# A DLRM tower: rounded table parts copied to PSUM by TensorE, dense features loaded transposed, and other PSUM banks for the transposes

## The diff under test

VectorE no longer subtracts the rounded part from SBUF: TensorE copies it, four chunks (512 columns) at a time, through an identity into PSUM bank 7, and VectorE subtracts from there, one part and three masks in turn. There is one such bank, so a copy waits for the subtraction before it, and in the first block each half of a pick is followed by one copy. The dense features come from DRAM already transposed, so their transposes go and ScalarE copies them into `X` by itself. The second tile's five groups go to banks 7, 6, 2, 7, 6 in place of 7, 6, 7, 6, 7, and the first tile of all uses bank 4 only. In block 0 both engines split the layer weights later, behind the copies of the second tile on ScalarE and behind two more tables' masks on VectorE. In the last block the dense part of layer 1 stands between the gram units instead of behind them.

```diff
-GROUPS = [[0, 6, 12, 18], [1, 5, 9, 13], [10, 15, 20], [11, 16, 21, 26], [22, 23, 24]]
+SPLIT_CHUNKS = 4
+PARTS = [(i, c, min(c + SPLIT_CHUNKS, CHUNKS[f])) for i, f in enumerate(KEPT) for c in range(0, CHUNKS[f], SPLIT_CHUNKS)]
+GROUPS = [[6, 12, 18], [1, 5, 9, 13], [10, 15, 20], [11, 16, 21, 26], [22, 23, 24]]
...
-TR_BANKS = [[7, 4, 7, 4, 7], [7, 6, 7, 6, 7]]
+TR_BANKS = [[7, 4, 7, 4, 7], [7, 6, 2, 7, 6]]
+TR_BANKS_FIRST = [4, 4, 4, 4, 4]
+HI_BANK = 7
...
# SyncE
+            sp.dma_start(ident[:, :], identity).then_inc(s_ident, 16)
             sp.dma_start(pick_raw[:, :, :], pick).then_inc(s_pick, 16)
...
-            sp.wait_ge(s_lo, tables_under(w1d_at, 8 * HID1))
+            sp.wait_ge(s_lo, parts_of(tables_under(w1d_at, WEIGHTS_END - w1d_at)))
...
# ScalarE
+            def dense_to_X(n):
+                act.wait_ge(s_dense[n % 2], 16 * (n // 2 + 1))
+                nc.scalar.copy(X[:, :, 0], dense_sb[:, n % 2, :])
             def dense_T_out(n):
-                act.wait_ge(s_tr_act, moved_act(2 * n + 1, 0))
                 if n >= 1:
                     act.wait_ge(s_m1, M1 * n)
-                nc.scalar.copy(dense_T_hi[:, :], X[:, :, 0]).then_inc(s_dT_hi, 1)
+                nc.scalar.copy(dense_T_hi[:, :], dense_sb[:, n % 2, :]).then_inc(s_dT_hi, 1)
...
+            act.wait_ge(s_ident, 16)
+            nc.scalar.copy(ident_r[:, :], ident[:, :]).then_inc(s_ident_r, 1)
...
                     row_numbers(PE_PAIRS + 1)
+                    groups_out(1, 0, 1, 2, 3, 4)
                     split_weights()
-                    groups_out(1, 0, 1, 2, 3, 4)
                     dense_T_out(0)
...
                     if not odd:
                         row_numbers(pair + 2)
+                    dense_to_X(n)
+                    dense_T_out(n)
                     groups_out(2 * n, 2)
...
                     y_out(n - 1)
-                    dense_T_out(n)
# VectorE
-            def split_table(i):
-                dve.wait_ge(s_hi, i + 1)
-                a, b = AT[KEPT[i]], AT[KEPT[i]] + CHUNKS[KEPT[i]]
-                minus(table_lo[0:ROWS_P, a:b], raw[i][0:ROWS_P], table_hi[0:ROWS_P, a:b]).then_inc(s_lo, 1)
+            def split_part(i, c0, c1):
+                dve.wait_ge(s_hi_copy, PARTS.index((i, c0, c1)) + 1)
+                a = AT[KEPT[i]]
+                rounded = ps[0:ROWS_P, HI_BANK, 0:(c1 - c0) * DIM].rearrange("p (c d) -> p c d", d=DIM)
+                nc.vector.tensor_tensor(table_lo[0:ROWS_P, a + c0:a + c1], raw[i][0:ROWS_P, c0:c1], rounded,
+                                        ALU.subtract).then_inc(s_lo, 1)
...
                     for j in range(NS):
-                        split_table(j)
-                        masks(0, j)
+                        parts = [part for part in PARTS if part[0] == j]
+                        for k, part in enumerate(parts):
+                            split_part(*part)
+                            masks(0, j, 3 * k, 3 * k + 3)
...
+                masks(n, NS + 1)
+                if n:
+                    dense_T_rest(n)
+                    groups_out(2 * n + 1, 1, 3)
+                masks(n, NS + 2)
                 if n == 0:
                     split_weights()
-                masks(n, NS + 1)
-                if n:
-                    groups_out(2 * n + 1, 1, 3)
-                masks(n, NS + 2)
-                if n == BLOCKS - 1:
-                    for i in range(COLS):
-                        last_fold(0, i)
-                dense_T_rest(n)
+                    dense_T_rest(n)
                 masks(n, NS + 3)
                 masks(n, NS + 4)
-            for i in range(COLS):
-                last_fold(1, i)
+            for t in range(2):
+                for i in range(COLS):
+                    last_fold(t, i)
# TensorE
+            def copy_part(k):
+                i, c0, c1 = PARTS[k]
+                a = AT[KEPT[i]]
+                pe.wait_ge(s_hi, i + 1)
+                if k:
+                    pe.wait_ge(s_lo, k)
+                nc.tensor.matmul(ps[0:ROWS_P, HI_BANK, 0:(c1 - c0) * DIM], ident_r[0:ROWS_P, 0:ROWS_P],
+                                 table_hi[0:ROWS_P, a + c0:a + c1].rearrange("p c d -> p (c d)"),
+                                 start=True, stop=True).then_inc(s_hi_copy, 1)
...
                     if n == 0:
-                        pe.wait_ge(s_lo, j + 1)
+                        pe.wait_ge(s_lo, parts_of(j + 1))
...
             def layer3(n):
+                if n + 1 < BLOCKS:
+                    wait_moved(2 * n + 3, 2)
...
+            first_row_numbers(0)
+            pe.wait_ge(s_ident_r, 1)
+            copy_part(0)
+            first_row_numbers(1)
+            copy_part(1)
+            copy_part(2)
+            copied = 3
...
-                        select(0, j)
+                        for half in range(2):
+                            while copied < parts_of(j + 1):
+                                copy_part(copied)
+                                copied += 1
+                            select(0, j, half, 2)
+                            if copied < len(PARTS):
+                                copy_part(copied)
+                                copied += 1
...
                 transposes(t + 1, 2)
+                if not more:
+                    last_dense(n, 0)
...
                 transposes(t + 1, 3)
+                if not more:
+                    last_dense(n, 1)
...
+                else:
+                    last_dense(n, 3)
...
+                if not more:
+                    pe.wait_ge(s_y, n)
+                    last_dense(n, 2)
                 for q in range(4):
                     gram(n, 3, q)
             last = BLOCKS - 1
-            last_dense(last, 0, M1)
```

More of the change, by code:

```diff
@@ L31 @@
 NL = len(GATHERED)
-assert sorted(GATHERED + [1 + f for f in KEPT]) == list(range(FEATS))
+assert sorted([0] + GATHERED + [1 + f for f in KEPT]) == list(range(FEATS))
 GROUPS_DVE = [1, 3]
@@ L90, with dlrm_kernel @@
     FOLDS += [f for f in (COLS - 1 - i, SPLIT - 1 - i) if f >= (SPLIT if f == COLS - 1 - i else 0)]
-def dlrm_kernel(nc, dense, ids, ids_kept, tables, w1, b1, w2, b2, w3, identity, pick, shifts, out):
+def dlrm_kernel(nc, dense_T, ids, ids_kept, tables, w1, b1, w2, b2, w3, identity, pick, shifts, out):
     fp32, f32r, i32 = mybir.dt.float32, mybir.dt.float32r, mybir.dt.int32
@@ L96, in dlrm_kernel @@
     ACT = mybir.ActivationFunctionType
-    dense_v = dense.rearrange("(t p) d -> t p d", p=TILE)
+    dense_T_v = dense_T.rearrange("d (n b) -> n d b", b=BLOCK)
     ids_v = ids.rearrange("(t p) f -> p t f", p=TILE)
@@ L131, in dlrm_kernel @@
         shift = sb("shift", [P, len(SHIFTS)])
+        dense_sb = sb("dense_sb", [P, 2, BLOCK])
         w3_sb = sb("w3_sb", [P, M2])
@@ L189, in dlrm_kernel @@
         first_r = at("first_r", [1 + FIRST, BLOCK], f32r, pick_at + 4 * FIRST * P + 4 * BLOCK)
-        assert 4 * FIRST * P + 8 * BLOCK <= NL * DIM * 4
+        ident_r = at("ident_r", [P, P], f32r, pick_at + 4 * FIRST * P + 8 * BLOCK)
+        assert 4 * FIRST * P + 8 * BLOCK + 4 * P <= NL * DIM * 4
         apart = at("apart", [P, ACT_CHUNKS, BLOCK], fp32, y_at)
@@ L198, in dlrm_kernel @@
         s_rows = [[sem(f"s_rows{t}_{g}") for g in range(NG)] for t in range(SLOTS)]
-        s_dense = [sem(f"s_dense{t}") for t in range(SLOTS)]
+        s_dense = [sem(f"s_dense{b}") for b in range(2)]
         s_ids = [sem(f"s_ids{b}") for b in range(ID_BUFS)]
@@ L217, in dlrm_kernel @@
         s_lo = sem("s_lo")
+        s_hi_copy = sem("s_hi_copy")
+        s_ident_r = sem("s_ident_r")
         s_w_sum = sem("s_w_sum")
@@ L250, in chunk_number, with parts_of, tr_bank @@
             return (i // NS) * ALL_CHUNKS + AT[KEPT[i % NS]] + c
+        def parts_of(n):
+            return sum(i < n for i, _, _ in PARTS)
+        def tr_bank(t, g):
+            return TR_BANKS[t % 2][g] if t else TR_BANKS_FIRST[g]
         def hot_number(i, c):
@@ L288, in group_out @@
             step = cols[1] - cols[0]
-            src = ps[:, TR_BANKS[t % 2][g], 0:len(cols) * TILE].rearrange("p (f b) -> p f b", b=TILE)
+            src = ps[:, tr_bank(t, g), 0:len(cols) * TILE].rearrange("p (f b) -> p f b", b=TILE)
             dst = tile_of_X(t)[:, :, cols[0]:cols[-1] + 1:step].rearrange("p b f -> p f b")
@@ L296, in _, with load_dense @@
         def _(sp):
-            def load_dense(t):
-                sp.dma_start(rows[:, t % SLOTS, 0, :], dense_v[t]).then_inc(s_dense[t % SLOTS], 16)
+            def load_dense(n):
+                sp.dma_start(dense_sb[:, n % 2, :], dense_T_v[n]).then_inc(s_dense[n % 2], 16)
             def load_ids(k):
@@ L323, in _ @@
             load_dense(0)
-            sp.dma_start(ident[:, :], identity).then_inc(s_ident, 16)
             for i in range(2, NS):
                 load_raw(i)
-            sp.wait_ge(s_pick_r, 1)
             load_dense(1)
@@ L332, in _ @@
             sp.dma_start(b2_sb[:, :], b2).then_inc(s_bias, 16)
```

(42 more changed lines are left out.)

## The computation

```python
e = stack([tbl_f[ids[:, f]] for f in range(26)], axis=1)
combined = concatenate([dense[:, None, :], e], axis=1)          # (2048, 27, 128)
inter = einsum('bfd,bgd->bfg', combined, combined)[:, iu, ju]   # 351 pairs
h = concatenate([dense, inter, dense], axis=1)                  # (2048, 607)
h = maximum(h @ W_top1 + b_top1, 0)                             # 512
h = maximum(h @ W_top2 + b_top2, 0)                             # 256
y = h @ W_top3
```

## The kernel as it stood

| what | before |
|---|---|
| time, median of 3 | 376.73 us (375.38 to 379.59) |
| the profiled execution: its time | 375.78 us |
| the profiled execution: its span | 374.0 us |
| busy over the span: TensorE | 343.7 us (92%) |
| busy over the span: VectorE | 302.1 us (81%) |
| busy over the span: ScalarE | 177.6 us (48%) |
| busy over the span: GpSimd | 263.8 us (71%) |
| 33.0 to 41.0 us: busy TensorE, VectorE | 6.53, 8.00 us of 8.00 |
| 47.0 to 51.5 us: busy TensorE, VectorE, ScalarE | 1.28, 3.65, 4.32 us of 4.50 |
| 51.5 to 58.0 us: granted TensorE clock | 0.56 of full |
| 111.3 to 153.6 us, one block: busy TensorE, VectorE | 41.28, 36.58 us of 42.30 |
| first fold of block 0 begins | 64.65 us |

### Its profile

The page is one execution under the profiler, slowest core; times in us unless marked ns, Lnnn a source line. Parts: engine busy times, 40 slices in busy tenths (PEclk is TensorE's granted clock), DMA queues, the critical chain, the costliest instruction groups (busy, mean ns, idle before and its releaser), DMA issues.

```text
span 374.0 us, 14497 instructions
## 1 busy us (share of the span) xinstructions
PE 343.7 (92%) x6276; PEld 312.1 (83%) x6276; DVE 302.1 (81%) x935; ACT 177.6 (48%) x293; POOL 263.8 (71%) x276
## 2 busy tenths in 40 slices
PE   2798869999989999999999999899999999999957
PEld 1797758998789978999789977799789987999746
DVE  1889788997889959998799959899589968994461
ACT  5489882444434542544534542444523543354403
POOL 5888777777777777777777777777777777777200
PEclk9999969999999999999999999999999999999999
DMA  7997653243332433243332433133332332122100
GB/s 160 257 259 195 164 126 80 56 114 85 87 87 58 105 93 90 51 106 94 85 88 59 102 102 83 51 93 93 80 107 57 85 88 80 53 56 53 31 4 0
DMA packets 20391, 34.74 MB, mean 93 GB/s; under 512 B 7651, under 2 KB 10357, under 8 KB 20328
## 3 DMA queue, kind: packets, MB, share of 16 engines
q0 software_dynamic: 8704, 17.84, 21.5%
q1 hardware_dynamic: 11624, 15.98, 14.6%
HBM read 33.79 MB, written 0.01 MB: 90 GB/s over the span
## 4 chain that ended last, share of the span: by engine, by line
PE 76%; SPq 9%; DVE 5%; DMA 3%; ACT 3%; issue 3%; ACTq 0%
PE ps L798 17%; PE ps L744 17%; PE ps L745 15%; PE ps L781 13%; PE ps L766 9%; DVE pairs L641 4%; DMA w1p<-in_b 3%; SPq L332 3%; SPq L313 2%; SPq L338 2%; PE ps L792 2%; PE ps L832 2%; ACT X L387 1%; PE ps L846 1%; DVE pairs L655 1%
## 5 line engine op out<-in xcount | busy, mean ns | idle before, releaser
L379 POOL DMA_INDIRECT rows<-in_tbl,idx x272 | 263.6, 969 | 84.9 <-issue 80.5
L609 DVE TENSOR_SCALAR onehot<-ps 125x256 fp32r<-125x256 f32 x590 | 200.7, 416 | 0.2 <-DVEq L596 0.2
L744 PE MATMUL ps<-onehot,table_hi 125*128 125x256 f32 x608 | 159.4, 298 | 6.0 <-DVE onehot L609 4.2
L745 PE MATMUL ps<-onehot,table_lo 125*128 125x256 f32 x608 | 153.3, 288 | 0.0
L744 PEld LDWEIGHTS ps<-onehot,table_hi 125*128 125x128 f32 x608 | 118.9, 196 | 12.9 <-issue 11.7
L745 PEld LDWEIGHTS ps<-onehot,table_lo 125*128 125x128 f32 x608 | 119.5, 196 | 0.0
L451 ACT COPY X<-ps 128x256 f32<-128x256 f32 x72 | 48.5, 697 | 96.9 <-PE ps L745 64.3
L781 PE MATMUL ps<-X 128*32 128x26 f32 x4096 | 58.6, 195 | 9.0 <-issue 5.9
L781 PEld LDWEIGHTS ps<-X 128*32 128x32 f32 x4096 | 46.3, 111 | 24.3 <-issue 15.2
L570 DVE COPY X<-ps 128x512 f32<-128x512 f32 x28 | 33.5, 1196 | 39.4 <-PE ps L766 39.4
L387 ACT COPY X<-ps 128x384 f32<-128x384 f32 (+1 forms) x52 | 54.6, 1055 | 13.1 <-PE ps L766 12.7
(11 more groups left out here) (60 smaller groups left out, 296.2 us busy)
## 6 DMA issues: line engine op xcount, KB each, us to landing
ids_i<-in_ids_kept SPq DMA_DIRECT2D x31, 250.0 KB
rows<-in_tbl,idx POOLq DMA_INDIRECT x272
raw<-in_tbl SPq DMA_DIRECT2D x7, 448.0 KB
raw<-in_tbl SPq DMA_DIRECT2D x2, 560.0 KB
rows<-in_dense SPq DMA_DIRECT2D x16, 64.0 KB
w1d<-in_w SPq DMA_DIRECT2D x2, 256.0 KB, 10.5
w_raw<-in_w SPq DMA_DIRECT2D x1, 512.0 KB, 14.1
w1p<-in_w SPq DMA_DIRECT2D x2, 246.0 KB
```

The costliest lines, as they stand in the source:

```text
L379: nc.gpsimd.indirect_dma_start(out=rows[:, t % SLOTS, GATHERED.index(col), :], out_offset=None, in_=tables[col - 1], in_offset=bass.Indire ...
L609: nc.vector.tensor_scalar(onehot[0:ROWS_P, q % RING, :], ps[0:ROWS_P, ID_BANKS[i // 2 % 2], half], float(c), None, ALU.is_equal).then_inc( ...
L744: nc.tensor.matmul(selected(j), table_hi[0:ROWS_P, AT[f] + c, :], hot, start=c == 0, stop=False)
L745: nc.tensor.matmul(selected(j), table_lo[0:ROWS_P, AT[f] + c, :], hot, start=False, stop=c == last_c).then_inc(s_used, 1)
```

## A guess before measuring

VectorE was taken to set the pace from 8 to 65 us, TensorE being busy 41.28 of 42.30 us in later blocks. Terms +6.5 - 3.8 - 1 + 0.5 gave about +2.3 us: likeliest 379 us, range 372 to 385.

## Timing with the edit

The kernel now needs 0.65% more time.

The changed kernel takes 379.32 us, the median of 20 executions (376.77 to 381.73), and the kernel before 376.75 us, also of 20 (374.58 to 379.59). The ratio is 1.0065 with an interval of 1.0039 to 1.0091: slower by 0.65%, some 2.5 us.

What follows compares the result with a forecast made beforehand.

Steps and rivals of the forecast that it cites:

- 6.5 us more for the tables: First block, VectorE's table splits: about 2 us more work and 7 us idle, 2.5 us of earlier waits absorbed.
- given back: the 3.8 us wait for the split weights goes: First block, ahead of fold 0: the 3.8 us wait goes, since the split weights stand behind more masks.
- The chain through the one bank: First block: a table's first copy stands behind a half pick; VectorE idles some 0.9 us a table, about 7 us over eight.
- the low clock at 51 us: First block: low clock behind TensorE's idle time at 47 to 51 us; goes if copies run ahead of VectorE.
- The rival's 371 us: First block: copies run ahead, only 2 us work added, weights' wait and low clock go; faster by over 1%: chance 0.22.
- Later blocks: Per later block two transposes go, 0.25 us, and some bank waits, against ScalarE's 0.77 us copies; 1 us saved in all.
- The dense part of the last block: Last block: the dense part costs 0.5 us among the grams, where before it ran under the folds.

## Review

### Why the prediction was right in its sum and wrong in its causes

Forecast were 379.0 us, 372 to 385, with slower by some 2.3 us as the likeliest sum; measured were 379.32 us, 2.5 us more than before. The sum came out, but several terms that make it up did not, and one move that it counted as a gain was the loss.

That the sum fits is in part luck. Forecast were 6.5 us more for the tables and 3.8 us less for the wait, so that the folds begin some 2.7 us later. In the profile they began 3.4 us later: the tables took 5.2 us more, the wait only 1.2 us less, a new wait for row numbers added 0.6 us, and VectorE's 0.9 us of waiting for TensorE ahead of the folds went. Two terms were too large by 1.3 and 2.6 us and stood against each other. The written terms add up to 2.2 us and not 2.3.

**The main cause of the measured outcome** is the new place of the weights' split in the first block: on ScalarE behind the second tile's groups, on VectorE behind 16 more masks. With that place alone put back, and the PSUM copies, the banks and the dense features kept, the ratio to the kernel before was 0.9992 (0.9960 to 1.0025), against 1.0065 (1.0039 to 1.0091) for the whole change. In the profiles VectorE's folds (they gather each sample's products for layer 1) then start at 65.8 and not 68.0 us, TensorE has work for 2.36 and not 0.51 us of the 4 us that they take, and the low clock (0.57) from 72 to 79 us does not come; the block behind it took 44.37 us in the changed kernel, 42.67 in the kernel before and 41.61 with the place put back.

How the place makes the median 2.5 us higher is shown less well than that it does. The profile of the changed kernel is its slowest execution, and the mean granted clock of its 20 executions, 0.985, is no lower than that of 51 executions of the kernel before, 0.982. Among executions with a mean clock of 0.986 the changed kernel took 379.0 us on average (11 executions) and the kernel before 376.6 and 376.9 us (8 on each of two chips). So a lower clock is not the loss of the median. The later folds, 3.4 us in the profile, are of the right size for it, but the folds of two executions of the same first block began at 68.0 and 69.7 us, so single profiles can't settle it.

**Step that failed: "given back: the 3.8 us wait for the split weights goes".** The wait only fell from 3.75 to 2.53 us, since ScalarE now makes the rounded weights after the groups. With the old place, and the tables ending as late, it is 1.17 us. What the prediction counted as its largest gain was the loss. Where the gathers are late, as with the tables split from SBUF, the new place even made this wait 7.8 us.

**The chain through the one bank.** Forecast was that VectorE idles 0.9 us in each of eight tables, 7 us. (Its own figures, a mask of 0.34 us, a half pick of 0.95 and 0.5 for copy and signals against three masks of 1.04, give 0.75 us and not 0.9.) A table of eight chunks was seen to take 3.23 us, against 3.12 before, with no wait: three copies are issued ahead of the first pick, so the one that a table's first subtraction needs stands ahead of the half pick and not behind it. The prediction put it one place too late. The waits that came are others: 4.9 us after the first one, 3.4 of them in the two last tables' stretch, against 2.5 us before. With 1.26 us of later start and 1.6 us of added work (13.1 us of splits for 11.5), the tables end 5.2 us later; forecast were 6.5. Of the three waits at the end, two follow TensorE's waits of 1.78 and 0.78 us for bank 4; no run took that bank's wait away cleanly, so its price is read from the trace alone: with a second bank won by taking one from ScalarE's row numbers, new waits for that bank came, and the kernel took 383.66 us.

**What was not seen: GpSimd.** A split from SBUF makes a gather that begins while it runs last about 1.57 us in place of 0.94. From PSUM it does not, and the second tile's last gather is issued at 44.1 and not 49.7 us. This is what the copies bring. With the tables from SBUF again the tables ended 6.7 us earlier and the time was the same, ratio 1.0078 (1.0043 to 1.0112), because TensorE then waited 5.0 us for gathers. With the weights' old place the copies gave 0.9992 against 1.0043 (1.0014 to 1.0071) without them, though these two intervals touch. The mean granted clock went the same way, 0.988 over the 12 executions with the copies and 0.976 over the 11 without; why is not shown. So the later tables, which the prediction took for the main cost, cost little or nothing in the end.

**What was not seen: the clock behind the folds.** The prediction spoke of the low clock at 51 us alone. In the profile that one went, as its rival said, but another came at 72 us, behind a stretch in which TensorE had done its picks and stood 3.5 us. The rival's 371 us did not come already because its two conditions failed: the tables ended 5.2 and not 2 us later, and 2.53 us of the weights' wait stayed. The Trainium skill's page "TensorE: Matmul & The Clock Gate", section "HAM oscillation — how this bites in real kernels", tells of a kernel whose clock is throttled again in its waits for data. The profiles here agree so far: 0.57 followed 0.51 busy us of 4 in the changed kernel, and full clock followed 2.36 of 4 with the split's place put back.

**Later blocks.** Forecast was 1 us saved in all. From the second transposes of folded pairs to the last, six stretches, the profiled execution saves 1.3 us, although its clock was 0.66 from 197 to 202 us, where the kernel before kept full clock. The first five of these stretches took 211.8 us in it and 208.9 to 211.7 us in the profiles of six other kernels with these parts, against 212.97 before. So they saved 1.2 to 4.0 us, and the term was too small by 0.2 to 3 us.

**The dense part of the last block.** Forecast was 0.5 us lost. The last block, up to the transposes of its folded pairs, took 38.10 us against 38.24, so the profile shows no loss ahead of the last folds: a gap of 2.15 us, in which TensorE waited for nothing that the profile shows, is 0.62 us with the dense matmuls between the grams. (In four other profiles with the dense matmuls there this block took 38.1 to 41.1 us, so 0.5 us is below what one profile can show.) Behind the folds the profiled execution lost 2.07 us, with a low clock. With the dense part put back it took 12.92 us against 11.45 from there to the end, also with a low clock, so that place is not shown to be the cause. The kernel with only this put back had a ratio of 1.0022 (0.9994 to 1.0051), which overlaps both that of the whole change and 1: whether a part of the loss lies here too stays open.

### What to carry to other kernels

In a prologue where every engine runs a fixed list, a move that ends one wait is priced by what stands behind it afterwards: the second look goes to the engine that will then stand idle, and to the clock behind that. Compare the clock over all executions before a low stretch of one profile is named as the cause. When a resource off the chain (here GpSimd's gathers) is late, an early step of another engine buys nothing until it is freed, so undo each part with and without the others. Where two versions of a schedule end close together, count work in front of each wait in order, one item at a time, before multiplying an assumed stall by the number of rounds.

### What the runs showed that was not expected

A subtraction with both inputs in SBUF lengthened the indirect gather that began while it ran from 0.94 to 1.57 us (at most 1.97, at a split of 1280 columns); with one input in PSUM all gathers of the second tile took 0.94 to 0.95 us. The order of the two starts counts: in the changed kernel gathers that began at 57.81 and 60.30 us, 0.01 and 0.02 us ahead of subtractions with both inputs in SBUF, took 0.94 us.

With the copies a low clock of TensorE can reach VectorE. In the profile of the kernel with only the dense part put back, the clock was 0.57 from 32 to 40 us, VectorE waited 2.42 and 1.89 us for copies in that time, and the last table's masks ended at 48.3 and not 46.0 us.

Taking both inputs from SBUF costs VectorE itself nothing: 0.685 us for 512 columns then, 0.687 us with one input in PSUM.

The low clock at the very end came in the profiled executions of the changed kernel and of all its six variants, whether TensorE stood 3.6 us before it or 2.0 us, and not in that of the kernel before, which stood 2.0 us as well. What decides it was not found.
